# A decoder layer: which engine rounds the second half of each feed-forward tile in the inner rows

**Profiler page.** One profiled execution on the slowest core, in us unless ns is written; L12 is line 12 of the kernel. 1 busy time (PEld: TensorE's weight loads), 2 busy tenths in 40 slices (PEclk: granted clock), 3 DMA queues, 4 the chain that ended last, 5 costly groups with the idle time before them and its releaser, 6 DMA issues.

```text
span 994.1 us, 11740 instructions
## 1 busy us (share of the span) xinstructions
PE 818.1 (82%) x4066; PEld 452.4 (46%) x4066; DVE 797.5 (80%) x953; ACT 591.6 (60%) x865; POOL 479.0 (48%) x283
## 2 busy tenths in 40 slices
PE   5778787465888889898877889896988799997798
PEld 1425445232553335564452434564564345663344
DVE  5869876696898988888897976978688997956874
ACT  3779779984277864633466766443366876443443
POOL 0546975684536625464437443365406664562010
PEclk9778997768799999998988999988999899999699
DMA  8677688767516636667436454575605675763000
GB/s 296 240 207 216 177 257 230 220 170 202 126 34 152 134 76 159 161 137 168 101 74 152 110 119 98 123 173 134 139 1 127 145 159 137 168 147 72 0 12 32
DMA packets 54815, 138.79 MB, mean 140 GB/s; under 512 B 7683, under 2 KB 8067, under 8 KB 54757
## 3 DMA queue, kind: packets, MB, share of 16 engines
q0 software_dynamic: 16128, 58.73, 31.1%
q1 hardware_dynamic: 38628, 79.32, 25.1%
HBM read 74.96 MB, written 4.35 MB: 80 GB/s over the span
## 4 chain that ended last, share of the span: by engine, by line
PE 42%; DVE 35%; ACT 14%; issue 7%; DMA 1%; DVEq 0%; POOL 0%; SPq 0%; ACTq 0%; POOLq 0%
PE bank L754 16%; DVE W L1738 11%; PE bank L967 7%; DVE PB L1727 6%; PE bank L783 4%; DVE U L1696 3%; PE bank L984 3%; ACT DEC L1203 3%; PE bank L802 3%; DVE BST L1673 2%; PE bank L861 2%; ACT W L1326 2%; PE bank L839 2%; DVE ARENA L1771 1%; DVE HAM L1891 1%
## 5 line engine op out<-in xcount | busy, mean ns | idle before, releaser
L1580 POOL TENSOR_TENSOR W<-W,CROW 128x1024 f32<-128x1024 f32 x128 | 321.1, 2509 | 239.2 <-DVE W L1738 188.1
L1738 DVE TENSOR_TENSOR_SCAN W<-DEC,PB 128x1024 f32<-128x1024 f32 x125 | 285.7, 2286 | 14.3 <-ACT DEC L1203 6.1
L1593 POOL DMA_DIRECT2D ACC<-W x112 | 98.4, 879 | 166.2 <-DMA ACC<-W 147.8
L1727 DVE TENSOR_TENSOR PB<-DU,PB 128x1024 f32<-128x1024 f32 x128 | 156.5, 1223 | 25.5 <-PE PB L923 21.2
L1203 ACT ACTIVATE DEC<-DT,ACOL 128x511 f32<-128x511 f32 x250 | 160.1, 710 | 21.4 <-DVE W L1738 20.3
L967 PE MATMUL bank<-W,ARENA 128*128 128x512 fp8e4 x512 | 127.8, 395 | 0.0
L923 PE MATMUL PB<-BC,ID 96*128 96x512 bf16 x128 | 50.7, 421 | 60.8 <-DVE W L1738 58.8
L1163 ACT ACTIVATE ARENA<-bank 128x512 f32<-128x512 f32 x56 | 32.3, 590 | 92.0 <-PE bank L754 51.0
L967 PEld LDWEIGHTS bank<-W,ARENA 128*128 128x128 bf16 x512 | 46.1, 100 | 66.2 <-issue 23.7
L1883 DVE SCALAR_TENSOR_TENSOR ARENA<-bank,SDQ,ARENA 128x512 f32<-128x512 f32 x64 | 46.8, 740 | 33.3 <-ACT ARENA L1303 15.3
L1303 ACT ACTIVATE ARENA<-bank,SDQ 128x512 f32<-128x512 f32 x64 | 43.1, 685 | 49.7 <-PE bank L967 49.4
(11 more groups left out here) (172 smaller groups left out, 1349.6 us busy)
## 6 DMA issues: line engine op xcount, KB each, us to landing
ACC<-W POOLq DMA_DIRECT2D x112, 512.0 KB, 4.8
CROW<-c_rows SPq DMA_DIRECT2D x128, 256.0 KB, 3.6
W<-in_wffn SPq DMA_DIRECT2D x27, 512.0 KB, 7.0
X<-in_wffn SPq DMA_DIRECT2D x21, 512.0 KB, 5.9
X<-in_x SPq DMA_DIRECT2D x7, 1024.0 KB, 8.2
out_dram<-X SPq DMA_DIRECT2D x16, 256.0 KB, 2.2
X<-in_ctxT SPq DMA_DIRECT2D x4, 512.0 KB, 4.7
ARENA<-in_x SPq DMA_DIRECT2D x1, 1024.0 KB, 6.4
```

The lines of the kernel that those rows point to most:

```text
L1580: pool.tensor_tensor(w, w, CROW[u % 2][:, :].unsqueeze(1).broadcast_to([P, 2, L]), ALU.mult)\
L1593: pool.dma_start(ACC[accumulator(u)][:, :, :], w, accum_op=ALU.add).then_inc(y_summed, 16)
L1727: dve.tensor_tensor(into, du, rows, ALU.mult).then_inc(dbu_done.sem, 1)
L1738: dve.tensor_tensor_scan(flat(W[u % 4]), flat(decay_of(u)), flat(PB[:, u % 2:u % 2 + 2, :]), 0.0, ALU.mult, ALU.add).then_inc(scan_done.se ...
```

**Timings so far.**

| | us |
|---|---|
| median of 3 runs | 993.59 |
| lowest, highest | 993.3, 995.66 |
| profiled execution, its own time | 995.87 |
| span of that execution | 994.1 |
| busy: TensorE (matmul) | 818.1 (82%) |
| busy: VectorE | 797.5 (80%) |
| busy: ScalarE | 591.6 (60%) |
| busy: GpSimd | 479.0 (48%) |

**Task.**

```python
def bit_linear(x, w, b):
    gamma_x = jnp.clip(jnp.max(jnp.abs(x), axis=-1, keepdims=True), 1e-05, None)
    scale_x = 127.0 / gamma_x
    x_dq = jnp.clip(jnp.round(x * scale_x), -128.0, 127.0) / scale_x
    gamma_w = jnp.clip(jnp.mean(jnp.abs(w)), 1e-05, None)
    w_dq = jnp.clip(jnp.round(w / gamma_w), -1.0, 1.0) * gamma_w
    return jnp.einsum('bsd,hd->bsh', x_dq, w_dq) + b
gate = silu(bit_linear(x, gate_w, gate_b))
val = bit_linear(x, val_w, val_b)
return bit_linear(gate * val, out_w, out_b)     # gate * val: 2048 wide
```

**Modification.** In the inner rows ScalarE rounds only the first half of each tile; VectorE rounds the second half, after the scan units that follow the tile's scales. One semaphore that counted two halves a tile becomes two, one for each half. The last row's rounding stays on VectorE and uses the two semaphores.

```diff
--- before.py
+++ after.py
@@ -619,7 +619,8 @@
         xr_ready = signal("xr_ready", 4)
         rp_step = signal("rp_step", 5)
         h_step = signal("h_step", 6 * TT)
-        hr_ready = signal("hr_ready", 2 * TT)
+        h0_ready = signal("h0_ready", TT)
+        h1_ready = signal("h1_ready", TT)
         bias_added = signal("bias_added", 1)
 
         block = ctx.enter_context(nc.Block())
@@ -969,7 +970,7 @@
 
             def hidden_T(f, t, j):
                 h = hidden_half(t, j // 2)[:, (j % 2) * 512:(j % 2) * 512 + 512]
-                transposes((f, "hT", t, j), lambda k: h[:, k * P:(k + 1) * P], [hr_ready.at(f, 2 * t + j // 2 + 1)])
+                transposes((f, "hT", t, j), lambda k: h[:, k * P:(k + 1) * P], [(h0_ready, h1_ready)[j // 2].at(f, t + 1)])
 
             def down(f, t):
                 key = (f, "O", t)
@@ -1313,10 +1314,9 @@
             def round_hidden(f, t):
 
                 act.wait_ge(*h_step.at(f, 6 * (t + 1)))
-                for half in range(2):
-                    h = hidden_half(t, half)
-                    act.activation(h, h, ACT.Identity, bias=MAGICC[:, :], scale=HAM[:, 3, t:t + 1])\
-                       .then_inc(hr_ready.sem, 1)
+                h = hidden_half(t, 0)
+                act.activation(h, h, ACT.Identity, bias=MAGICC[:, :], scale=HAM[:, 3, t:t + 1])\
+                   .then_inc(h0_ready.sem, 1)
 
             def ternary(j):
 
@@ -1905,12 +1905,19 @@
                 dve.tensor_scalar(HAM[:, 3, t:t + 1], HAM[:, 2, t:t + 1], 127.0, None, ALU.mult)\
                    .then_inc(h_step.sem, 1)
 
+            def round_second_half(f, t):
+
+                dve.wait_ge(*h_step.at(f, 6 * (t + 1)))
+                h = hidden_half(t, 1)
+                dve.tensor_scalar(h, h, HAM[:, 3, t:t + 1], MAGIC, ALU.mult, ALU.add).then_inc(h1_ready.sem, 1)
+
             def round_hidden(f, t):
 
                 dve.wait_ge(*h_step.at(f, 6 * (t + 1)))
                 for half in range(2):
                     h = hidden_half(t, half)
-                    dve.tensor_scalar(h, h, HAM[:, 3, t:t + 1], MAGIC, ALU.mult, ALU.add).then_inc(hr_ready.sem, 1)
+                    dve.tensor_scalar(h, h, HAM[:, 3, t:t + 1], MAGIC, ALU.mult, ALU.add)\
+                       .then_inc((h0_ready, h1_ready)[half].sem, 1)
 
             def result(f, t):
                 dve.wait_ge(*R.full_at(f, "O", t))
@@ -2085,6 +2092,8 @@
                             units(b, "f", t, c)
                     hidden_scales(f, t)
                     units(b, "f", t, HC - 1)
+                    if new:
+                        round_second_half(f, t)
                     if not new:
                         round_hidden(f, t)
                         if t:
```

**Estimate beforehand.** The prediction took VectorE, fullest in the inner rows' feed-forward, as the bound: 6.0 us for eight paid roundings less about 1.0 us given back is +5.0 us, so 993.6 + 5.0 = 998.6 us, range 992.5 to 1003.0.

**Effect.** Slower: a run takes 0.63% more time than it did.

| | before | after |
|---|---|---|
| median, us (7 runs each) | 993.59 | 1001.17 |
| lowest to highest, us | 993.3 to 995.8 | 997.04 to 1003.17 |
| after / before, 95% interval | | 1.0063 (1.0046 to 1.008) |
| span of the profiled execution, us | 994.1 | 999.4 |
| ScalarE busy, us | 591.6 | 578.7 |

The kernel became slower by 0.63%, about 6.3 us; the ratio counts all runs, and the two medians lie 7.6 us apart. ScalarE lost 12.9 us of work and VectorE gained 11.5 us.

The account below looks back on a forecast made before the run.

Parts of the forecast that it names:

- the direction: Whole kernel: slower by over 0.3%, chance 0.62; within 0.3%, 0.25; faster by over 0.3%, 0.13.
- VectorE as the engine to watch: Feed-forward stretches of the three inner rows: VectorE is the fullest engine, busy 63.11 of 69.00, 58.02 of 65.00, 63.51 of 71.00 us.
- the way in which it could have ended not slower: Three stretches: VectorE's 20.4 us idle takes all 9.0 us added and ScalarE gives back 3.6 us, so 990.0 us.
- eight of twelve roundings paid in full: Inner rows' feed-forward: eight VectorE roundings of 0.75 us cost their full length, four are hidden in VectorE's idle time.
- the term for the added work: VectorE in the inner rows' feed-forward: 8 x 0.75 = 6.0 us added to the kernel's time.
- VectorE's late draining: Inner rows' feed-forward: whatever VectorE drains late also frees TensorE's banks late; no separate size given.
- what ScalarE's relief returns: TensorE's transposes: about 1.0 us of 3.6 us waiting for ScalarE's rounding comes back, only the second half's wait going away.

**Why the kernel became slower, and where the prediction held.**

**The cause.** Twelve roundings of 0.75 us were added to VectorE in stretches where it is busy over 89% of the time (63.11 of 69.00 us, 58.02 of 65.00, 63.51 of 71.00) and sits in the loop that frees TensorE's banks. With nobody rounding the second half the kernel took 992.34 us (0.9985 of before); with VectorE rounding it, 1001.17 us (1.0063); with a maximum of the same 0.75 us in its place, 1002.45 us (1.0084); with one of 0.15 us, 994.84 us (1.0004). So it is VectorE's occupied time that costs, not the split of ScalarE's work, not the second semaphore, and not the presence of one more instruction. The cost does not grow in step with the length: with a maximum of 1.21 us the kernel took 1002.91 us (1.0094).

**Right: the direction, and VectorE as the engine to watch.** The forecast was 998.6 us, slower by 5.0 us; the medians differ by 7.6 us, and the ratio says 6.3 us. That VectorE's 20.4 us of idle time in the three stretches would absorb the added 9.0 us, the way in which it could have ended not slower, did not happen: of that idle time only 5.6 us, at four of the twelve places, stood directly behind the place of a rounding (1.18, 0.38, 2.04 and 2.04 us).

**Nearly right, with some luck: eight of twelve roundings paid in full.** The prediction took eight without saying which places and why. How late VectorE runs against before, read by setting the same instruction of both traces side by side, shows nine paid, at about 0.78 us each, in the first, second and fourth tiles. The third tile's three are free, because VectorE waits for ScalarE's gate behind them: with only those three on VectorE the kernel took 993.99 us, 0.9999 of before. VectorE in the change's trace at such a place (timeline; the idle time and its end in brackets):

```profile
582.33 0.75 DVE L1912 TENSOR_SCALAR ARENA<-ARENA,HAM 128x1024 f32<-128x1024 f32 x1
584.34 0.75 DVE L1883 SCALAR_TENSOR_TENSOR ARENA<-bank,SDQ,ARENA 128x512 f32<-128x512 f32 x1 [1.26 <-ACT ARENA L1304]
```

**Too small: the term for the added work.** The prediction said that VectorE's late draining also frees TensorE's banks late, but gave it no price; its term for the added work was 6.0 us, against 7.7 us measured between the run without the second rounding and the change. In the trace, behind the second tile's rounding of the second inner row, TensorE waits 1.57 us for VectorE where it had waited 0.91 us, its granted clock while the next products run is 0.50 where it had been 1.00 (1.2 and 2.4 GHz), and eight products take 3.59 us and not 1.90. VectorE's next gated product then waits for TensorE, and VectorE is 2.04 us later. In the first inner row the same happens (eight products take 2.96 us, and VectorE is 0.94 us later); behind the third feed-forward TensorE waits for the rounding itself, which makes another 0.91 us. Elsewhere time comes back. The price does not follow the length of the delay: with a maximum of 8 columns (0.15 us) in the rounding's place the same wait grew by 0.07 us and the products took 2.82 us, and with the rounding moved behind the gated product of chunk 1 the wait had not grown at all and they took 2.67 us. So that the clock was low is shown, and that the longer wait brought it down is not. How much of the 7.7 us these steps make was not isolated.

**Misjudged: what ScalarE's relief returns.** The prediction expected 1.0 us back from the 3.6 us for which TensorE's transposes had waited for ScalarE's rounding, because a part of that wait was for the second half. None of it was: the wait stayed at 3.6 us, and in two more waits, 3.7 us in all, TensorE's transposes now wait for VectorE's rounding. With nobody rounding the second half the relief returned 1.5 us (0.9985, interval 0.9974 to 0.9995), so that the term came near by luck, since the time came back at another place: behind the second feed-forward, ScalarE's silu for the next row no longer stands behind a second rounding, and TensorE's eight products took 3.63 us and not 5.26.

**Not foreseen, and of no visible weight in the medians: the holds by GpSimd.** Three of the twelve roundings took 0.83, 2.92 and 1.29 us; each had begun while an instruction of GpSimd ran, and ended just after it. With a maximum of 0.75 us in the rounding's place, which is not held, the kernel was no faster (1002.45 us). The 2.92 us rounding put VectorE 2.51 us later, of which 1.49 us came back at its next wait for TensorE; with the maximum VectorE gained 0.41 us at this tile, but it lost 1.40 us behind the third feed-forward, where TensorE's products ran at a lower granted clock (0.67 for 1.00). So what the holds cost in all stays open. The Trainium skill, page "SBUF — State Buffer", section "Who interferes with whom", says that VectorE's `tensor_scalar` can enter a mode that takes the port pair shared with GpSimd, whoever comes first keeps it for the whole instruction, and `tensor_reduce` never contends on trn2; the trace agrees, with 2.92 us for the rounding and 0.76 us for the maximum, both begun while a 2.65 us instruction of GpSimd ran.

The place of the rounding does not matter as such: after the gated product of chunk 1 instead of ahead of chunk 0 the kernel took 1002.49 us (1.009).

**What to carry to other kernels.**

Here, work moved from an engine that was 72 to 78% busy to one that was over 89% busy was paid at the receiver nearly in full (7.7 us for 9.0 us of added work), and what the giver won back (1.5 us for 14.8 us) was set by who waited for it at that place, not by the time that it was spared. Price an added instruction slot by slot: behind each place look at what ends the next idle time of that engine; where it waited for another engine anyway the instruction was free here, elsewhere it cost about its length. Where the delayed engine feeds TensorE, look at the granted clock of the next products too: here, behind a wait that had grown by 0.66 us, eight of them took 3.59 us and not 1.90.

**What was not expected of the hardware.**

- A VectorE rounding of 128x1024 float32 (0.75 us alone) that began during a GpSimd instruction ended 0.55 to 0.57 us after that instruction's end (549.20 against 548.63 us, 783.08 against 782.53, 312.10 against 311.54), so it took 2.92, 1.29 and 0.83 us. Four that began 0.17 to 0.18 us before one took 0.73 us.
- VectorE's maximum took 0.15 us for 8 columns, 0.75 us for 584 and 1.21 us for 1024, and the same while GpSimd ran.
- After TensorE had waited 1.14 and then 1.57 us with one 0.39 us product between, its next eight products took 3.59 us; after 1.14 and 0.91 us they took 1.90 us. With the rounding moved behind the gated product of chunk 1 they took 2.67 us after the same 1.14 and 0.91 us.
